# A layer norm's shift on VectorE: one scalar_tensor_tensor per pair of graphs, or one tensor_scalar per graph

## What was changed

The one instruction on the [128, 2] tiles of a pair, with the vectors mean and rstd as its two inputs, becomes two instructions on [128, 1], one per graph, with mean as the input and rstd as the per-partition scalar. The semaphore is raised by the second.

```diff
             def shift_of(layer, p):

                 dve.wait_ge(rstd_made[layer], p + 1)
-                nc.vector.scalar_tensor_tensor(out=shift[p][:], in0=mv[p][:, :, 0], scalar=-1.0, in1=rstd[p][:], op0=ALU.mult,
-                                               op1=ALU.mult).then_inc(shift_made[layer], 1)
+                for g in range(GB):
+                    last = nc.vector.tensor_scalar(shift[p][:, g:g + 1], mv[p][:, g, 0:1], rstd[p][:, g:g + 1], -1.0, ALU.mult, ALU.mult)
+                last.then_inc(shift_made[layer], 1)
```

## What the kernel has to compute

```python
h = maximum(layernorm(x), 0)
a = relu(adj @ (h @ W1) + b1)
a = relu(adj @ (a @ W2) + b2)
x = x + adj @ (a @ W3) + b3

h = maximum(layernorm(x), 0)
q, k = split(h @ Wqk, 2); v = h @ Wv
w = rowsum(q * (adj @ (k * mask))) * mask / 16
x = x + softmax(w over nodes)[:, :, None] * v

def layernorm(x):                       # over the 256 features
    return (x - mean) / sqrt(var + 1e-5)
```

## Baseline

| | before |
|---|---|
| time, median of 3 (lowest to highest) | 60.35 us (60.28 to 60.47) |
| span of the profiled execution, slowest core | 58.7 us |
| spans of the 8 cores | 57.9 to 58.7 us |
| granted TensorE clock, mean of a core | 0.992 to 1.000 |
| TensorE busy | 53.1 us, 90% |
| VectorE busy | 41.9 us, 71%, 123 instructions |
| ScalarE busy | 32.7 us, 56% |
| GpSimd busy | 25.7 us, 44% |
| the 8 shifts (L419) | 4.0 us, mean 503 ns |
| chain that ended last, by engine | PE 64%, DMA 10%, DVE 8%, ACT 7% |

### One profiled run, no edit

How to read it: one execution, slowest core, us unless ns; L and a number is a source line. 1 busy time by engine, 2 the same in 40 slices (tenths; PEclk the granted TensorE clock), 3 DMA queues, 4 the chain that set the end, 5 groups by cost and what they waited for, 6 DMA issues and landing times.

```text
span 58.7 us, 1121 instructions; the slowest of 8 cores (57.9 to 58.7 us)
## 1 busy us (share of the span) xinstructions
PE 53.1 (90%) x393; PEld 47.6 (81%) x393; DVE 41.9 (71%) x123; ACT 32.7 (56%) x70; POOL 25.7 (44%) x32
## 2 busy tenths in 40 slices
PE   1999959999999999999999949999999999999900
PEld 0333549989999999999999939989999998998800
DVE  2047467989948329916998999996999989266930
ACT  5300893363929584515690998947899766604000
POOL 4004402606098585999769849764022000350000
PEclk9999999999999999999999999999999999999997
DMA  0889999984100000000000000000000000004193
GB/s 0 205 221 139 266 315 329 264 294 165 40 0 11 0 0 0 0 6 0 0 0 11 0 0 6 0 0 0 0 0 0 0 11 0 0 0 179 74 356 106
DMA packets 2885, 4.40 MB, mean 75 GB/s; under 512 B 320, under 2 KB 1216, under 8 KB 2880
## 3 DMA queue, kind: packets, MB, share of 16 engines
q1 hardware_dynamic: 2880, 4.33, 25.4%
HBM read 3.28 MB, written 1.05 MB: 74 GB/s over the span
## 4 chain that ended last, share of the span: by engine, by line
PE 64%; DMA 10%; DVE 8%; ACT 7%; SPq 3%; issue 2%; POOL 2%; DVEq 0%
PE psum L530 49%; DMA aT<-in_adjT 10%; PE psum L561 5%; PE psum L608 5%; DVE x_pair L494 4%; PE psum L639 2%; DVE shift L419 2%; ACT h L304 2%; POOL rstd L270 2%; ACT node_hi L341 2%; PE psum L550 1%; ACT feat L320 1%; SPq L212 1%; ACT s L325 1%; ACT e_row L355 1%
## 5 line engine op out<-in xcount | busy, mean ns | idle before, releaser
L270 POOL TENSOR_TENSOR rstd<-mv,minus_half 128x2 f32<-128x2 f32 x8 | 6.3, 792 | 14.1 <-DVE mv L413 14.1
L304 ACT ACTIVATE h<-x_pair,shift,rstd 128x256 f32<-128x256 f32 x16 | 8.8, 599 | 6.0 <-DVE shift L419 5.9
L404 DVE BATCH_NORM_STATS2 stats<-x_pair 128x6 f32<-128x256 f32 x16 | 6.0, 414 | 2.7 <-DMA x_pair<-in_x 2.5
L542 PE MATMUL psum<-zeros 128*128 128x512 bf16 x13 | 5.7, 632 | 1.2 <-DVE zeros L380 1.2
L286 POOL TENSOR_TENSOR feat_lo<-feat,feat_hi 128x512 fp32r<-128x512 f32 x4 | 5.6, 1389 | 2.0 <-DVE feat_hi L440 2.0
L530 PE MATMUL psum<-w_hi,feat_hi 128*128 128x256 f32 x32 | 5.4, 290 | 0.1
L320 ACT ACTIVATE feat<-psum,first 128x256 f32<-128x256 f32 x8 | 3.4, 473 | 3.4 <-PE psum L530 3.4
L530 PE MATMUL psum<-w_hi,feat_lo 128*128 128x256 f32 x32 | 5.2, 286 | 0.0
L277 POOL TENSOR_TENSOR x_pair<-x_pair,b_all 128x512 f32<-128x512 f32 x4 | 5.2, 1294 | 0.1
L542 PEld LDWEIGHTS psum<-zeros 128*128 128x128 bf16 x13 | 1.8, 145 | 4.2 <-issue 3.0
L530 PE MATMUL psum<-w_lo,feat_hi 128*128 128x256 f32 x32 | 5.1, 282 | 0.0
(11 more groups left out here) (83 smaller groups left out, 144.1 us busy)
## 6 DMA issues: line engine op xcount, KB each, us to landing
x_pair<-in_x SPq DMA_DIRECT2D x4, 256.0 KB, 4.7
w_raw<-in_w SPq DMA_DIRECT2D x3, 256.0 KB, 6.0
out<-x_pair SPq DMA_DIRECT2D x3, 256.0 KB, 2.1
qk<-in_qkT SPq DMA_DIRECT2D x2, 256.0 KB, 8.1
aT<-in_adjT SPq DMA_DIRECT2D x3, 128.0 KB, 6.6
wv_raw<-in_wv SPq DMA_DIRECT2D x1, 256.0 KB, 7.8
out<-x_pair SPq DMA_DIRECT2D x2, 128.0 KB, 2.1
first<-in_first SPq DMA_DIRECT2D x1, 134.0 KB, 4.9
```

Of the source, the lines that this page charges most:

```text
L270: pool.tensor_tensor(rstd[p][:], mv[p][:, :, 1], minus_half[:], ALU.pow).then_inc(rstd_made[layer], 1)
L304: nc.scalar.activation(dst[p][:, g], x_pair[p][:, g], ACT.Relu, bias=shift[p][:, g:g + 1], scale=rstd[p][:, g:g + 1]).then_inc(made, 1)
L404: last = nc.vector.bn_stats(stats[p][:, g, 0:6], x_pair[p][:, g, :])
L542: nc.tensor.matmul(psum[:, BANKS - 1, :], zeros[:, 0:P], zeros[:], start=True, stop=True)
```

## On the chip

The kernel now needs 1.0% less time.

| | before | after |
|---|---|---|
| time, median | 60.41 us (60.27 to 60.77, 20 runs) | 59.81 us (59.62 to 60.87, 20 runs) |
| ratio | | 0.990, 95% interval 0.988 to 0.992 |
| span of the slowest core | 58.7 us | 57.9 us |
| spans of the 8 cores | 57.9 to 58.7 us | 57.3 to 57.9 us |
| VectorE busy, instructions | 41.9 us, 123 | 40.7 us, 131 |

The change made the kernel faster by 0.60 us (60.41 - 59.81); by the interval 0.5 to 0.7 us. One of the 20 executions after, that of 60.87 us, ran at a lower granted clock on cores 4 to 7 (0.973 to 0.982), and the ratio leaves it out. The new code has one line more, which moved all later lines by one, so L420 is the shift and L609 is o2.

The account below looks back on a forecast made before the run. TensorE was taken to bound the kernel from about 9 us to 52 us. The sum was 60.35 - 0.76 (idle time) + 0.1 (opening) - 0.15 (restart) = 59.5 us, range 59.2 to 60.2 us.

Parts of the forecast that it names:

- The old instruction streams two inputs from SBUF and waits for GpSimd.: Second block's first shift: 1.25 us instead of 0.15 because its two SBUF inputs wait for GpSimd's 1.28 us tensor_tensor.
- The tensor_scalar has one streamed input, so it should not wait.: New shift on VectorE: unhindered by GpSimd, like single-input statistics; 1.25 us becomes 0.26 on the chain, 0.99 us less.
- Reading rstd as a per-partition scalar may wait as well.: Counter-case at the shift: still 1.24 us plus a second instruction of 0.11 us, time 60.5 us; no separate chance given.
- TensorE's 0.76 us come back, and 0.1 to 0.2 us more for the restart.: TensorE before L608: its whole 0.76 us idle time returns, and restarting without a pause may give 0.1 to 0.2 us.
- The second term: TensorE after the removed wait: restarting without a pause may give another 0.1 to 0.2 us, 0.15 in the sum.
- the 0.26 us of the prediction: Expected VectorE time of the two tiny instructions replacing one shift, as the aggregates take.
- The other two held shifts: Shifts elsewhere also held on VectorE: said to lie off the path, so no gain was counted for them.
- The opening pays 0.1 us.: Before TensorE's start: other shifts grow by 0.11 us each, but only the very first counts, adding 0.1 us.

## Afterwards

### Why the prediction was right

The prediction was 59.5 us, within 59.2 to 60.2; the kernel took 59.81 us. The direction and the place of the gain held. One term of its sum was too small, and one of its reasons was wider than the traces allow.

**The main cause.** One instruction out of eight was worth the whole gain. The second block's first shift took 1.24 us in place of 0.16 because it came 0.06 us behind the start of a GpSimd tensor_tensor of 1.28 us and could not run until that one ended. ScalarE's steps behind it came later by as much: the normalized features, their masked copy, and the copy that the fourth pair's second adjacency product reads. TensorE waited 0.76 us for that copy. With that one shift in the new form, the part of the kernel from the second pair's first-layer product to the end (the later part) fell from 43.58 to 42.66 us, the same 42.66 us as with all eight changed, and the kernel took 0.985 of the time before (0.980 to 0.989).

**The old instruction streams two inputs from SBUF and waits for GpSimd.** Right, and shown from both sides. Two scalar_tensor_tensors of one element per partition, still with both vectors streamed, took 1.31 us together and the kernel was no faster (1.003, 1.000 to 1.006). The unchanged instruction, with a 0.31 us memset put on GpSimd ahead of its tensor_tensor, took 0.16 us and the kernel was as fast as with the change (0.988, 0.981 to 0.994). The Trainium skill, in "SBUF — State Buffer", section "Who interferes with whom", states that a VectorE instruction with two SBUF inputs contends with a GpSimd instruction that reads SBUF and not with one that only writes it, and that who issues first holds the other off. These runs agree: 1.24 us beside the tensor_tensor, 0.16 us beside the memset. The other order is in the trace of the kernel before: a GpSimd power that began 0.17 us behind a VectorE tensor_tensor with two SBUF inputs took 1.06 us, and one that began while VectorE was idle 0.70 us.

**The tensor_scalar has one streamed input, so it should not wait.** It does not wait, but the reason given is too wide, and there was some luck in it. It was drawn from statistics with one input that ran at their usual pace beside GpSimd. In the same trace a cast of 128x512, also with one input in SBUF, took 1.26 us beside a GpSimd tensor_tensor, and 0.42 us where GpSimd was idle. So one input alone is not enough. No run shows which property of the small tensor_scalar lets it through: the single element per partition or the instruction itself.

**Reading rstd as a per-partition scalar may wait as well.** This was called the strongest way to the other side. It does not wait: three pairs of tensor_scalars ran beside GpSimd tensor_tensors in 0.32 to 0.34 us, and a pair beside nothing took 0.33 us.

**TensorE's 0.76 us come back, and 0.1 to 0.2 us more for the restart.** Right in size. The later part lost 0.92 us on the mean of the cores: the 0.76 us of idle time, and 0.16 us by which that adjacency product now begins before the transposes ahead of it end; the product itself takes 1.16 us either way. The second term had been given without a row behind it. The first just fitted: the pair of tensor_scalars took 0.33 us and not the 0.26 us of the prediction, and ScalarE's copy was ready 0.04 us before the product began. The other two held shifts, of 1.21 and 0.79 us, were called off the path and are: with both still held the later part was just as short.

**The opening pays 0.1 us.** The opening is the part from the first statistics to the second pair's first-layer product. This term was mis-sized, in two ways. The pair of tensor_scalars takes 0.33 us, so each shift that was not held grows by 0.17 us and not by 0.11. And two such shifts, not one, stand ahead of TensorE: VectorE's second aggregate waits behind the first shift, GpSimd's second power behind that, then the second shift, then the features. So the shortest openings grow by 2 x 0.17 = 0.34 us (8.54 to 8.88 us), less where an input comes late, and the mean of the 8 traced cores grows by 0.22 us (8.68 to 8.90). 0.92 - 0.22 = 0.70 us, and 0.60 was measured, 0.5 to 0.7 by its interval; measured again on another chip it was 0.70 us. That time spent on VectorE in the opening does reach the end was shown by adding eight more tensor_scalars there: the shortest openings grew by 0.97 us and the time by 0.70.

**What stays open** is how much of the opening's cost the slowest core pays. With the first block's shifts alone changed, the kernel took 0.998 of the time (0.994 to 1.002), at most 0.1 us longer, where the shortest openings would allow 0.3 us. The mean opening moves from one execution to the next by as much as the change moves it: 8.68, 8.78 and 8.93 us in three traces with the old shifts there, 8.90, 8.97 and 9.01 us in three with the new. The transfers of the adjacency can hide part of the cost; they were not changed in any run. So the 0.92 us are shown; the division of the lost 0.3 us between the opening and the scatter of the runs is not.

### What to carry to other kernels

Where a tiny VectorE instruction takes about a microsecond more in some places than in others, lay GpSimd's timeline beside it. If it ends with a GpSimd instruction that began first, look at its operands: here the form with two streamed SBUF inputs was held, and the small tensor_scalar with the other vector as a per-partition scalar got through. One input is no guarantee, as the held cast shows. Change only the instances that stand ahead of an idle time of the bound engine; here one was worth 0.92 us, two were worth nothing, and two of the others cost up to 0.34 us. A short write-only instruction on GpSimd that lets VectorE go first did the same without touching VectorE.

### What was not expected of the hardware

A tensor_scalar on one element per partition, with a per-partition scalar, takes longer than a scalar_tensor_tensor on two elements with two streamed inputs. This is the shift's group on VectorE in the kernel after (busy us, mean ns of one):

```profile
L420 DVE TENSOR_SCALAR shift<-mv,rstd 128x1 f32<-128x1 f32 x16 | 2.7, 208 | 2.0 <-POOL rstd L270 2.0
```

One takes 202 to 215 ns where the scalar_tensor_tensor took 151 to 162 when it was not held, and a row of four took 0.58 us, so each further one adds 0.125 us ((0.58 - 0.205) / 3). Two scalar_tensor_tensors of one element took 0.22 to 0.23 us.

A cast with a single SBUF input can be held as the shift was. These are GpSimd and then VectorE in the kernel before, core 5:

```profile
21.41 1.29 POOL L277 TENSOR_TENSOR x_pair<-x_pair,b_all 128x512 f32<-128x512 f32 x1
...
21.72 1.26 DVE L432 CAST feat_hi<-feat 128x512 fp32r<-128x512 f32 x1 [2.08 <-ACT feat L320]
22.91 0.42 DVE L440 CAST feat_hi<-feat 128x512 fp32r<-128x512 f32 x1
```

The first cast ends 0.28 us behind GpSimd's tensor_tensor; the second, of the same shape, runs while GpSimd is idle. On the 8 cores of the kernels before and after the first cast took 1.26 to 1.28 us. No run changed it, so that GpSimd is the cause is read from the times alone. GpSimd took longer in its turn where VectorE had begun first:

```profile
29.76 0.65 DVE L436 TENSOR_TENSOR feat_lo<-feat,feat_hi 128x512 fp32r<-128x512 f32 x1
...
29.93 1.06 POOL L270 TENSOR_TENSOR rstd<-mv,minus_half 128x2 f32<-128x2 f32 x1 [0.96 <-DVE mv L413]
...
40.13 0.70 POOL L270 TENSOR_TENSOR rstd<-mv,minus_half 128x2 f32<-128x2 f32 x1 [1.04 <-DVE mv L413]
```
